# A graph layer's edge pass: VectorE's additions and TensorE's query products in another order

**Profile.** The page is one execution under the profiler, slowest core; times in us unless marked ns, Lnnn a source line. Parts: engine busy times, 40 slices in busy tenths (PEclk is TensorE's granted clock), DMA queues, the critical chain, the costliest instruction groups (busy, mean ns, idle before and its releaser), DMA issues. The chain is left out here.

```text
span 7463.0 us, 97031 instructions
## 1 busy us (share of the span) xinstructions
PE 6229.8 (83%) x25396; PEld 4182.0 (56%) x25396; DVE 4783.0 (64%) x9039; ACT 3499.1 (47%) x7980; POOL 2881.6 (39%) x3027
## 2 busy tenths in 40 slices
PE   0878888879977888888897888888879855999999
PEld 0855555546675555555566755555546622666666
DVE  3578888865556888887454588888855575233223
ACT  0566666642245666666222566666632211222222
POOL 1267666730015667665000366766610032000000
PEclk9999999979988999999898899999989997999999
DMA  5876666630057666665002866666610011000000
GB/s 142 273 216 207 203 206 206 206 98 31 30 182 244 203 204 207 206 206 166 26 30 82 283 202 203 208 202 204 201 56 31 31 65 30 23 22 22 22 22 17
DMA packets 603202, 1010.75 MB, mean 135 GB/s; under 512 B 113687, under 2 KB 436723, under 8 KB 602835
## 3 DMA queue, kind: packets, MB, share of 16 engines
q0 software_dynamic: 207120, 674.60, 30.0%
q1 hardware_dynamic: 379107, 318.02, 14.0%
q10 hardware_dynamic: 16608, 13.97, 0.6%
HBM read 847.70 MB, written 158.62 MB: 135 GB/s over the span
## 5 line engine op out<-in xcount | busy, mean ns | idle before, releaser
L733 POOL DMA_INDIRECT arena<-scratch_rows,idx_key x2496 | 2548.5, 1021 | 1187.3 <-issue 578.6
L818 PE MATMUL psum<-table,arena 128*128 x4992 | 1340.7, 393 | 84.4 <-ACT arena L750 67.0
L832 PE MATMUL psum<-arena 128*128 128x264 f32 x2496 | 839.2, 419 | 577.3 <-issue 556.4
L818 PEld LDWEIGHTS psum<-table,arena 128*128 128x128 f32 x4992 | 963.7, 196 | 243.1 <-issue 90.7
L770 ACT COPY table<-psum 128x264 f32 x1248 | 464.4, 372 | 1226.7 <-PE psum L836 1225.4
L926 DVE SCALAR_TENSOR_TENSOR table<-table,started,psum 128x264 f32 x1248 | 601.7, 482 | 532.6 <-PE psum L836 511.8
L381 POOL TENSOR_TENSOR arena<-arena 128x4 f32<-128x4 f32 x117 | 24.0, 205 | 2357.7 <-DVE arena L353 2357.7
L836 PE MATMUL psum<-arena 128*128 128x264 f32 x2496 | 921.8, 452 | 0.0
L832 PEld LDWEIGHTS psum<-arena 128*128 128x128 f32 x2496 | 439.9, 196 | 719.7 <-issue 681.0
L903 DVE TENSOR_TENSOR arena<-psum,arena 128x1024 f32<-128x1024 f32 x624 | 753.3, 1207 | 83.3 <-DMA arena<-scratch_rows,idx_key 56.0
L757 ACT ACTIVATE arena<-iota_row,keycol 128x128 bf16<-128x128 f32 x2496 | 794.6, 392 | 0.0
(11 more groups left out here) (208 smaller groups left out, 7934.7 us busy)
## 6 DMA issues: line engine op xcount, KB each, us to landing
scratch_rows<-arena SPq DMA_DIRECT2D x294, 384.0 KB, 3.0
arena<-scratch_keyrow SPq DMA_DIRECT2D x624, 128.0 KB, 4.2
arena<-scratch_rows,idx_key POOLq DMA_INDIRECT x2496, 4.0
arena<-scratch_state SPq DMA_DIRECT2D x52, 512.0 KB, 3.8
scratch_state<-arena SPq DMA_DIRECT2D x39, 512.0 KB, 2.9
arena<-scratch_state POOLq DMA_DIRECT2D x147, 128.0 KB, 3.2
arena<-scratch_masks SPq DMA_DIRECT2D x156, 96.0 KB
arena<-in_x SPq DMA_DIRECT2D x1, 6656.0 KB, 21.7
```

What stands on the lines that cost most here:

```text
L733: pool.indirect_dma_start(out=slots(n)[:, q, 0:KV], out_offset=None, in_=dram.rows, in_offset=bass.IndirectOffsetOnAxis(ap=k.idx_key[:, m: ...
L818: t = pe.matmul(k.psum[:, 2 * (n % 2) + q // 2, (q % 2) * D:(q % 2 + 1) * D], pick_t[n % 2][:, q, :], k.queries[:, ds(blocks[q], 1), :].re ...
L832: pe.matmul(k.psum[:, A_BANK + pair, 0:RW], pick[n % 2][:, 2 * pair, :], rows[:, 0], start=True, stop=True)
```

**Starting point.**

- time, median of three: 7458.22 us
- profiled execution: 7464.55 us
- its span: 7463.0 us
- PE busy: 6229.8 us, 83%
- DVE busy: 4783.0 us, 64%
- ACT busy: 3499.1 us, 47%
- POOL busy: 2881.6 us, 39%
- granted TensorE clock, mean: 0.956

**Computes.**

```python
q_dst = Q[dst]
kt = _typed_transform(K[src], W_E[l], edge_type)
scores = jnp.sum(q_dst * kt, axis=-1) / scale
scores = scores * mu[l].T[edge_type]
m = jax.ops.segment_max(scores, dst, num_segments=N)
e = jnp.exp(scores - m[dst])
s = jax.ops.segment_sum(e, dst, num_segments=N)
w = e / (s[dst] + 1e-10)
agg = jax.ops.segment_sum(V[src] * w[..., None], dst, num_segments=N)
```

**Patch.** TensorE's step puts the first half of the next step's query products ahead of the even pair's sum, and the second half ahead of the odd pair's sum. VectorE's step begins with the addition of the previous step's odd sum, adds the even sum ahead of `reduce`, and has `scan_back` and `enter_visits` between the two; the last odd sum is added behind the loop.

```diff
@@ TensorE's step
+                if n + 1 < NQ:
+                    expand(n + 1, row, 0)
                 if old >= 0:
                     gather_up(2 * old, row[4])
                 if has and at == 2:
                     to_visits(c)
                 if n + 1 < NQ:
-                    expand(n + 1, row, 0)
+                    expand(n + 1, row, 1)
                 if old >= 0:
                     gather_up(2 * old + 1, row[5])
-                if n + 1 < NQ:
-                    expand(n + 1, row, 1)
@@ VectorE's step
+                if old >= 1:
+                    add(2 * old - 1, blocks[1])
                 if has and at == 1:
                     chain(c)
...
-                if n < NQ:
-                    reduce(n)
-                if has and at == 0:
-                    scan_back(c)
-                if has and at == 1:
-                    enter_visits(c)
                 if old >= 0:
                     if old % 4 == 0 and old:
                         rescale(old // 4, blocks[0])
                     add(2 * old, blocks[0])
                 if has and at == 0:
+                    scan_back(c)
+                if has and at == 1:
+                    enter_visits(c)
+                if n < NQ:
+                    reduce(n)
+                if has and at == 0:
                     spread_ends(c)
                 if has and at == 1:
                     join(c)
-                if old >= 0:
-                    add(2 * old + 1, blocks[1])
-                if has and at == 1:
                     join_back(c)
                     measure_gap(c)
                 if 0 <= old + 1 < NQ:
                     weigh(old + 1)
+            add(V // 2 - 1, blocks[1])
```

**Predicted.** A new edge-pass loop through TensorE and ScalarE's line 750 was to set 6.69 us a step (6.59 plus 0.1) against 5.84; 0.85 more over 600 steps, about 510 to 560 us, gave 7990 us, range 7840 to 8120.

**Outcome.** Change in run time: +7.8%.

The kernel takes 8042.64 us after the change (median of four runs, 8026.95 to 8048.63) against 7458.02 us before (median of four): a ratio of 1.0778, 95% interval 1.0754 to 1.0802. It is 584.6 us slower. The profiled execution's span is 8044.9 us, its mean granted clock 0.955, before 0.956.

The account below looks back on a forecast made before the run.

Parts of the forecast that it names:

- The loop through ScalarE's matrix: Edge pass: first half of products waits for line 750, made last in ScalarE's step; 6.69 us a step against 5.84.
- VectorE's edit would help alone: Edge pass, VectorE: putting the second addition into the next step opens the old 5.84 us loop; no separate gain given.
- The sum: Edge-pass step after the change: loop of 6.59 us plus an estimated 0.1 makes 6.69, against 5.84 before.
- The plain loop: Edge pass: even sum 1.57 us, ScalarE's step 4.08, semaphore 0.1, half of the products 0.84; 6.59 in all.
- the extras: Edge-pass step: ScalarE's exponents, once in four steps, and TensorE's small products add an estimated 0.1 us.
- 600 steps of 624 to bear the cost: Edge pass, three layers: some 200 of 208 steps a layer hold products and sums; about 510 to 560 us more.
- The strongest way to the other side: Edge pass: matrix in time, GpSimd's four gathers set 5.3 us a step, ending at 7135 us; chance of faster 0.07.

**Why the prediction was right, and where a size was off.**

**The loop through ScalarE's matrix: right, and the main cause.** The prediction said that half of the query products, moved ahead of the even sum, would wait for the matrix that ScalarE makes last in its step, behind the copies of both sums. That closes a loop of products, even sum, ScalarE's whole step and again products. TensorE waited for that matrix 1078.0 us in the whole kernel after the change, 606 times, against 67.0 us and 6 times before, when the prediction had it never late. With the matrix made one step sooner and both edits kept, that wait fell to 64.6 us and the kernel from 8042.64 to 7222.89 us. With TensorE's edit alone it took 8075.85 us, with VectorE's alone 7184.04. TensorE's edit is the cause, by way of the late matrix.

**VectorE's edit would help alone: right.** The second addition used to stand between the odd sum and the next weighing, which TensorE's even sum waits for. With VectorE's edit made and TensorE's order left as it was, the kernel gained 269 us of its 7453.39, and VectorE's wait for sums went from 511.8 us to 50.7. That the addition put off did this, and not `reduce`, which moved with it, is argued from the loop and not shown apart. Beside TensorE's edit VectorE's bought 33 us (8075.85 to 8042.64; 45 us by the ratios to the kernel before, 1.0839 and 1.0778): the loop that it opens was then no longer the longest.

**The sum: 6.69 us a step forecast, 6.97 measured; 5.84 before, 5.91 measured.** The plain loop (half of the products, even sum, ScalarE's step, a semaphore) was forecast at 6.59 us. The shortest steps after the change, about four in ten, measured 6.65: products 0.76 where 0.84 was forecast, even sum 1.67 for 1.57, ScalarE 4.08 as forecast, and 0.15 between ScalarE's matrix and the next weight load for a semaphore's 0.1, which no row of before gave. The misses of the first two nearly cancel, which is luck. The term that was too small is the extras, an estimated 0.1 us for ScalarE's exponents and TensorE's small products. Undisturbed steps came in fours of about 6.65, 6.65, 7.16 and 6.85 us, 6.83 on average, so the extras are 0.18 us over 6.65. The step of 6.85 holds the exponents. In the one of 7.16 a small product of the chain of scans (`to_visits`, line 856) stands between the two sums; the timeline of the kernel after:

```profile
2604.10 0.72 ACT L750 ACTIVATE arena<-arena,ones 128x512 f32<-128x512 bf16 x1
...
2606.69 0.71 PE L836 MATMUL psum<-arena 128*128 128x264 f32 x2
...
2607.33 0.40 PE L856 MATMUL psum<-arena,sel_back 8*128 8x32 f32 x2
...
2609.39 0.71 PE L836 MATMUL psum<-arena 128*128 128x264 f32 x2
...
2610.23 0.38 ACT L770 COPY table<-psum 128x264 f32 x1 [0.39 <-PE psum L836]
...
2611.26 0.72 ACT L750 ACTIVATE arena<-arena,ones 128x512 f32<-128x512 bf16 x1
```

The odd sum ends 2.70 us after the even one here (2607.40 to 2610.10), against 2.17 in a step without that product, and ScalarE stands 0.39 us for it in front of its second copy.

The rest, from 6.83 to 6.97, is for the most part granted clock. The windows view of the kernel after (stretch us, busy by engine, granted clock, DMA share, GB/s) shows one place with a stretch at the lower of TensorE's two levels, behind 7 us at full clock in which PE was busy for 4.92:

```profile
2612.00:2619.00 7.00, 4.92 (x21) 3.29 (x21) 6.09 (x9) 4.15 (x11) 4.16 (x5) 1.00 0.59 172
2619.00:2623.00 4.00, 4.00 (x12) 2.90 (x13) 1.37 (x4) 0.77 (x3) 2.42 (x3) 0.67 0.75 217
```

and the timeline of the same kernel what it did to the even sum and to the step:

```profile
2613.84 0.71 PE L836 MATMUL psum<-arena 128*128 128x264 f32 x2
...
2618.11 0.72 ACT L750 ACTIVATE arena<-arena,ones 128x512 f32<-128x512 bf16 x1
...
2620.85 1.25 PE L836 MATMUL psum<-arena 128*128 128x264 f32 x2
...
2626.33 0.72 ACT L750 ACTIVATE arena<-arena,ones 128x512 f32<-128x512 bf16 x1
```

At a granted clock of 0.67, part of the stretch at 1.2 GHz, the second product of the even sum's visits took 1.25 us for 0.71, and that step 8.22 us. Of the 114 steps between 2703.3 and 3498.2 us, 11 were over 7.4 us long, and 10 of these hold a stretch at 1.2 GHz; the other 103 had a mean of 6.85. Before, 5 of 134 were that long, all with such a stretch, and the others had a mean of 5.84. So the long steps add an estimated 0.13 us a step after the change and 0.07 before it, and the clock is a small part of the difference of 1.06. What the clock costs was not tried by itself.

**600 steps of 624 to bear the cost: about right.** 584.6 us over 600 steps are 0.97 us each, forecast 0.85. In the middle of the second layer a step grew by 1.06 us, which would make 636 us over 600; some of it comes back at the end of each layer. In the third, from the start of the last matrix (line 750) to that of the last weighing (line 916) it was 52.2 us before the change (5452.6 to 5504.8) and 41.0 us with it (6044.8 to 6085.8); in the other two layers the gain is about as large. The remaining 18 us or so were not traced.

**The strongest way to the other side, 7135 us if the matrix were in time, with GpSimd's gathers as the next floor at 5.3 us a step: did not happen here, but the floor is real.** Where the matrix was in time the kernel took 7184.04 us with TensorE's order of before, and 7222.89 with both edits, and GpSimd worked almost without waiting for another engine, at 5.51 and 5.58 us a step. The floor lay above 5.3 because the gathers themselves grew from 1021 ns to 1077 and 1092.

**What to carry to other kernels.**

An operation that is moved ahead in one engine's list takes its own waits ahead with it: for every input, look up what its maker does first, and whether that in turn waits for what is now behind the moved operation. Go round the loop once with durations from the trace before trusting the engine's idle time: here TensorE's gap of about 1 us a step looked free to fill, and filling it from the wrong side cost 1 us a step. Look also at when a buffer is filled, and not only at how many there are: the matrix already had two buffers, and making it one step sooner, without any added work, was worth 820 us.

**What the runs showed of the hardware.**

A gather's issue on GpSimd that begins during VectorE's weighing ends only some 0.82 us after the weighing does. The timeline of the kernel with both edits and the matrix sooner:

```profile
2606.64 0.95 POOL L733 DMA_INDIRECT arena<-scratch_rows,idx_key  x1 [0.30 <-issue]
...
2607.76 1.21 DVE L916 TENSOR_TENSOR arena<-arena 128x1024 f32<-128x1024 f32 x1
...
2607.89 1.91 POOL L733 DMA_INDIRECT arena<-scratch_rows,idx_key  x1 [0.30 <-issue]
...
2609.50 1.20 DVE L903 TENSOR_TENSOR arena<-psum,arena 128x1024 f32<-128x1024 f32 x1
...
2610.10 0.94 POOL L733 DMA_INDIRECT arena<-scratch_rows,idx_key  x1 [0.30 <-issue]
```

The gather that began 0.13 us into the weighing ended at 2609.80, 0.83 us after the weighing did, and took 1.91 us instead of 0.95; the one that began while VectorE multiplied queries from PSUM (2609.50 to 2610.70) took 0.94. In that kernel between 2700 and 3300 us, the 105 gathers that began within a weighing had a mean of 1.54 us, and the other 322 one of 0.96. Of the 105, 88 began between 0.02 and 1.05 us into the weighing, and each of them ended 0.81 to 0.84 us after it. Of the gathers that began within the multiplication none took over 0.96 us. In the kernel before, gathers that began within a weighing had a mean of 1.20 us and the others one of 0.96: they began later within it, 0.83 us into it on average against 0.50. So the floor of GpSimd's gathers is no constant: it moves with what VectorE does beside it.

The Trainium skill, in "GPSIMD Engine Reference", section "1. Specifications", says that GpSimd shares its SBUF interfaces with VectorE and contends with VectorE instructions that have two SBUF inputs. This trace agrees: the weighing has two inputs in SBUF, and the multiplication, with one in PSUM, left a gather at 0.94 us.
